# AdaLN block with linear and windowed attention: repeated waits left out, W2's last rows packed, gates in the weights, more of the linear attention on VectorE

**Profile.** How to read it: one execution, slowest core, us unless ns; L and a number is a source line. 1 busy time by engine, 2 the same in 40 slices (tenths; PEclk the granted TensorE clock), 3 DMA queues, 4 the chain that set the end, 5 groups by cost and what they waited for, 6 DMA issues and landing times.

```text
span 446.7 us, 10231 instructions; the slowest of 8 cores (440.4 to 446.7 us)
## 1 busy us (share of the span) xinstructions
PE 403.5 (90%) x3426; PEld 330.4 (74%) x3426; DVE 307.1 (69%) x973; ACT 278.1 (62%) x677; POOL 320.1 (72%) x331
## 2 busy tenths in 40 slices
PE   1888789969999999999999999999999999996776
PEld 1544557756777788888989888877798778885675
DVE  2288886766878796786677586788958697545230
ACT  3335463557667574868795578497778577864330
POOL 3028999999799988888965667987973859516322
PEclk9998989979999999999999999999999999999885
DMA  7760110020122000300110112010000000000100
GB/s 152 250 188 1 50 47 27 23 63 6 61 63 55 7 3 2 105 9 2 54 48 7 33 33 94 26 65 7 7 8 1 8 7 14 8 7 0 55 12 23
DMA packets 15555, 18.24 MB, mean 41 GB/s; under 512 B 4044, under 2 KB 11664, under 8 KB 15248
## 3 DMA queue, kind: packets, MB, share of 16 engines
q1 hardware_dynamic: 15504, 17.59, 13.8%
HBM read 15.48 MB, written 1.05 MB: 37 GB/s over the span
## 4 chain that ended last, share of the span: by engine, by line
PE 70%; POOL 7%; ACT 5%; DVE 5%; issue 5%; DMA 4%; SPq 2%; POOLq 0%; DVEq 0%; ACTq 0%
PE bank L559 26%; PE bank L758 11%; PE bank L566 11%; PE bank L734 6%; PE bank L717 5%; PE bank L550 4%; DMA BA<-in_ba 2%; PE bank L651 2%; PE bank L634 1%; DMA xs<-X 1%; POOL WKQV_low L1330 1%; SPq L533 1%; DMA xs<-ZERO 1%; PE bank L684 1%; POOL sm L1304 1%
## 5 line engine op out<-in xcount | busy, mean ns | idle before, releaser
L1354 POOL TENSOR_TENSOR probs<-probs,share_of 128x512 f32<-128x512 f32 x64 | 66.4, 1048 | 34.6 <-DVE share_of L1182 34.5
L918 ACT ACTIVATE probs<-probs,negmax 128x256 f32<-128x256 f32 x128 | 63.6, 501 | 14.7 <-DVE negmax L1172 14.5
L1341 POOL TENSOR_TENSOR rnorm<-clamped,HALF 128x8 f32<-128x8 f32 x32 | 53.7, 1682 | 4.0 <-DVE clamped L1159 3.6
L758 PE MATMUL bank<-zT_high,W_high 128*128 128x256 f32 x176 | 49.8, 283 | 0.0
L758 PE MATMUL bank<-zT_low,W_high 128*128 128x256 f32 x176 | 48.8, 277 | 0.0
L758 PE MATMUL bank<-zT_high,W_low 128*128 128x256 f32 x176 | 48.8, 277 | 0.0
L1172 DVE CUSTOM_DVE_ANT_0 probs<-bank,MASK 128x256 f32<-128x256 f32 x112 | 42.1, 421 | 3.2 <-issue 3.2
L559 PE MATMUL bank<-WKQV_high,xT_high 128*128 128x512 f32 x96 | 42.8, 446 | 0.8 <-DVE negmax L1172 0.5
L566 PE MATMUL bank<-IDENT,probs 128*128 128x128 f32 x256 | 38.4, 280 | 4.2 <-POOL probs L1354 2.3
L559 PE MATMUL bank<-WKQV_low,xT_high 128*128 128x512 f32 x96 | 38.1, 397 | 0.0
L559 PE MATMUL bank<-WKQV_high,xT_low 128*128 128x512 f32 x96 | 38.1, 397 | 0.0
(11 more groups left out here) (173 smaller groups left out, 1195.9 us busy)
## 6 DMA issues: line engine op xcount, KB each, us to landing
staged<-in_w SPq DMA_DIRECT2D x6, 640.0 KB
staged<-in_wqkv SPq DMA_DIRECT2D x6, 512.0 KB
ROT<-in_rotary SPq DMA_DIRECT2D x2, 1024.0 KB, 8.7
X<-in_x SPq DMA_DIRECT2D x8, 128.0 KB, 5.5
staged<-in_wo SPq DMA_DIRECT2D x8, 128.0 KB
out_x<-X SPq DMA_DIRECT2D x8, 128.0 KB, 1.7
xs<-X SPq DMA_DIRECT2D x16, 56.0 KB, 1.9
WA<-in_waT SPq DMA_DIRECT2D x1, 512.0 KB, 6.4
```

Source lines behind the costliest of these rows:

```text
L758: mm = nc.tensor.matmul(held(pair, key)[:, k * 2 * P:(k + 1) * 2 * P], W1[a][:, c, at:at + P], zT[b][:, c], start=(c == 0 and i == 0), sto ...
L918: ins = nc.scalar.activation(rows, rows, ACT.Exp, scale=-1.0, bias=negmax[:, h:h + 1], accum_out=den[:, h:h + 1])
L1341: G.tensor_tensor(rnorm[q][:], clamped[q][:], HALF[:].to_broadcast((P, LH)), ALU.pow).then_inc(done[f"root_{key}"], 1)
L1354: G.tensor_tensor(probs, probs, share_of[:, h:h + 3:2].unsqueeze(2).to_broadcast((P, 2, 2 * WINDOW)), ALU.mult).then_inc(done[f"share{b}"], 1)
```

**Old kernel.**

| | us |
|---|---|
| time, median of 3 runs | 447.79 (446.09 to 448.14) |
| profiled execution, its own time | 448.53 |
| span of its slowest core | 446.7 (the eight: 440.4 to 446.7) |
| PE busy | 403.5 (90%), weight loads 330.4 (74%) |
| DVE busy | 307.1 (69%) |
| ACT busy | 278.1 (62%) |
| POOL busy | 320.1 (72%) |

**Task.**

```python
mod = (silu(c) @ wmod).reshape(6, 256)             # sa, ca, ga, sb, cb, gb
ga, gb = (sign * maximum(abs(.), 0.25) for each)
h = layernorm(x) * (1 + ca) + sa
x = x + ga * linear_attention(h)                    # 16 heads of 16, elu+1 features, causal, then Wo and bo
h = layernorm(x) * (1 + cb) + sb
y = h
for l in range(2):                                  # DEPTH
    q, k, v = split(shift_token(y) @ wqkv[l])       # 8 heads of 64
    q, k = rotary_xpos(l2norm(q) * qs, l2norm(k) * ks)
    y = y + local_attention(q, k, v) @ wo[l]        # window 128, this block and the one before
    z = layernorm(shift_token(y)) * lg + lb
    a, g = split(z @ w1[l] + b1[l])                 # 682 wide each
    y = y + (a * gelu(g)) @ w2[l] + b2[l]
x = x + gb * y
```

**Patch.**

- The waits in `after` and `claim` go through `wait`, which leaves one out if the same engine has already waited for that semaphore at that count or higher, or has already waited for a later step of the same producing engine.
- W2's last 42 rows are loaded twice, into partitions 0 to 41 and 64 to 105 of the last chunk; the high part of the hidden rows lies in the first and the low part in the second, so that the last chunk takes two matmuls where it took three (and adds low*low).
- The gate ga is multiplied into Wo of the linear attention once, and gb into W2 of the last layer once. b2, gb and the residual x1 of the last layer are now brought into X before the result of W2 is added, and not after.
- `a_x1` adds the PSUM bank to X on DVE (before, a_gate on DVE multiplied and a_x1 on POOL added). The second norm is two passes on DVE; before, it was one on DVE and two on POOL.
- All four causal masks of a tile are applied by DVE from PSUM, and the ScalarE copies for them are gone (COPIED = 0).
- The tables ORDER and BANK are new throughout: the same kinds of steps in another order, on other banks.

```diff
-COPIED = 2
+COPIED = 0
...
-LOADS_OF = {"k": 1, "q": 1, "v": 1, "wo": 4, "w1_0": 2, "w1_1": 2, "nw": 2}
+LOADS_OF = {"k": 1, "q": 1, "v": 1, "wo": 4, "w1_0": 2, "w1_1": 2, "nw": 3}
...
 ORDER = {
     "SP":
...
     "PE":
...
-     "narrow:14 narrow:15",
...
     "ACT":
...
     "DVE":
...
     "POOL":
...
 }
...
 BANK = {
...
 }
 
...
+WITHIN = ("rotate_q", "f_hid_high", "f_hid_low", "f_gelu0", "f_gelu1", "f_gelu2")
+RAISES = {"rotate_q": ["add_q_done"]}
+
+
+def places():
+
+    at = {}
+    for engine in ("PE", "ACT", "DVE", "POOL"):
+        for place, (step, n) in enumerate(tiles_in_order(engine)):
+            keys = [f"{FILLS[step][-1]}_filled"] if step in FILLS else []
+            for name in keys + RAISES.get(step, []) + ([f"{step}_done"] if step in SIGNALS and step not in WITHIN else []):
+                at[name, n + 1] = (engine, place)
+    return at
+
+
+PLACE = places()
...
+        waited, reached = {}, {}
+
+        def wait(eng, signal, count):
+
+            if waited.get((eng, signal.name), 0) >= count:
+                return
+            waited[eng, signal.name] = count
+            producer, place = PLACE.get((signal.name, count), (None, 0))
+            if producer is not None:
+                if reached.get((eng, producer), -1) > place:
+                    return
+                reached[eng, producer] = place
+            eng.wait_ge(signal, count)
+
         def after(eng, signal, tile, back=0):
 
             if tile.n + 1 - back > 0:
-                eng.wait_ge(signal, tile.n + 1 - back)
+                wait(eng, signal, tile.n + 1 - back)
 
         def claim(pe, tile, key):
 
             if BEFORE[key, tile.n] is not None:
                 old, n = BEFORE[key, tile.n]
-                pe.wait_ge(done[DRAINED_BY[old]], n + 1)
+                wait(pe, done[DRAINED_BY[old]], n + 1)
...
                 if key == "nw":
                     load(to[:, 0:HC - 1], w2[l, 0:FULL].rearrange("(c p) n -> p c n", p=P), pieces_loaded)
-                    load(to[0:LAST, HC - 1], w2[l, FULL:HID], pieces_loaded)
+                    for half in range(2):
+                        load(to[half * LD:half * LD + LAST, HC - 1], w2[l, FULL:HID], pieces_loaded)
...
             def store(tile):
                 if tile.l == DEPTH - 1:
-                    sp.wait_ge(done["finish"], 2 * tile.t + 2)
+                    after(sp, done["add_f"], tile)
                     sp.dma_start(out[tile.t], X[tile.t][:]).then_inc(stored, 16)
...
             def a_out(tile):
                 if tile.n == 0:
-                    pe.wait_ge(rows_loaded, 16 * ROW_LOADS)
+                    pe.wait_ge(gated_weights, 1)
                 after(pe, done["a_keep_o"], tile)
                 project(tile, "awo", [oaT[:, c] for c in range(KC)], [WOA[:, c] for c in range(KC)], D)
...
+                claim(pe, tile, "nw")
+                own = slice(tile.n % 2 * P, (tile.n % 2 + 1) * P)
+                for m in range(HC):
+                    if m % 2 == 0 and tile.n % 2 == 0:
                         pe.wait_ge(done["f_hid_low"], tile.n // 2 * (HC // 2) + m // 2 + 1)
-
-                own = slice(tile.n % 2 * P, (tile.n % 2 + 1) * P)
-                rows = [slice(0, P if m < HC - 1 else LAST) for m in range(HC)]
-                project_split(tile, "nw", [[part[rows[m], m, own] for part in hid] for m in range(HC)],
-                              [[part[rows[m], m] for part in W2] for m in range(HC)], D, hid_ready)
+                    for a, b in ((0, 0), (0, 1), (1, 0)) if m < HC - 1 else ((0, 0), (0, 1)):
+                        mm = nc.tensor.matmul(held(tile, "nw")[:, 0:D], hid[a][:, m, own], W2[b][:, m], start=(m == 0 and a == b),
+                                              stop=(m == HC - 1 and b == 1))
+                mm.then_inc(filled["nw"], 1)
...
                     else:
                         act.wait_ge(filled[key], l * TILES)
+                if tile.n == DEPTH * len(PIECES) - 1:
+                    act.wait_ge(gated_weights, 2)
                 to, raw = piece(key, 0)
                 copy(to, raw).then_inc(done["w_high"], 1)
...
             def hid_high(pair):
                 if pair.n > 0:
                     act.wait_ge(filled["nw"], 2 * pair.n)
+                else:
+                    copy(hid[0][:, HC - 1].rearrange("p (a t) -> p a t", a=2), ZERO[:].unsqueeze(1).to_broadcast((P, 2, P))).then_inc(hid_cleared, 1)
                 for g in range(HC // 2):
                     after(act, done[f"f_gate{g}"], pair)
-                    two = slice(2 * g, 2 * g + 2)
-                    copy(hid[0][:, two], gated_hid[:, two]).then_inc(done["f_hid_high"], 1)
+                    if g < HC // 2 - 1:
+                        ins = copy(hid[0][:, 2 * g:2 * g + 2], gated_hid[:, 2 * g:2 * g + 2])
+                    else:
+                        copy(hid[0][:, 2 * g], gated_hid[:, 2 * g])
+                        act.wait_ge(hid_cleared, 1)
+                        ins = copy(hid[0][0:LAST, HC - 1], gated_hid[0:LAST, HC - 1])
+                    ins.then_inc(done["f_hid_high"], 1)
...
-            def a_gate(tile):
+            def a_x1(tile):
                 after(dve, filled["awo"], tile)
-                after(dve, done["a_x1"], tile, back=1)
-                V.tensor_tensor(gated[:], held(tile, "awo")[:, 0:D], GATE_A, ALU.mult).then_inc(done["a_gate"], 1)
+                after(dve, done["a_pre"], tile)
+                V.tensor_tensor(x1[tile.t][:], X[tile.t][:], held(tile, "awo")[:, 0:D], ALU.add).then_inc(done["a_x1"], 1)
 
             def a_stats2(tile):
                 after(dve, done["a_x1"], tile)
                 moments_of(tile, 1, x1[tile.t][:])
 
             def a_norm2(tile):
+                dve.wait_ge(done["a_keep_rows"], 1)
+                after(dve, done["a_meanvar2"], tile)
+                V.scalar_tensor_tensor(out=X[tile.t][:], in0=x1[tile.t][:], scalar=a_meanvar[1][:, 0:1], in1=SCALE_B,
+                                       op0=ALU.subtract, op1=ALU.mult).then_inc(done["a_norm2"], 1)
+
+            def a_mod(tile):
+                after(dve, done["a_norm2"], tile)
                 after(dve, done["a_root2"], tile)
-                V.tensor_scalar(X[tile.t][:], x1[tile.t][:], a_meanvar[1][:, 0:1], a_rstd[1][:], ALU.subtract,
-                                ALU.mult).then_inc(done["a_norm2"], 1)
+                V.scalar_tensor_tensor(out=X[tile.t][:], in0=X[tile.t][:], scalar=a_rstd[1][:], in1=SHIFT_B,
+                                       op0=ALU.mult, op1=ALU.add).then_inc(done["a_mod"], 1)
...
             def hid_low(pair):
                 for g in range(HC // 2):
                     dve.wait_ge(done["f_hid_high"], pair.n * (HC // 2) + g + 1)
-                    two = slice(2 * g, 2 * g + 2)
-                    V.tensor_tensor(hid[1][:, two], gated_hid[:, two], hid[0][:, two].bitcast(F32), ALU.subtract).then_inc(done["f_hid_low"], 1)
+                    own = slice(2 * g, 2 * g + 2 if g < HC // 2 - 1 else HC - 1)
+                    ins = V.tensor_tensor(hid[1][:, own], gated_hid[:, own], hid[0][:, own].bitcast(F32), ALU.subtract)
+                    if g == HC // 2 - 1:
+                        ins = V.tensor_tensor(hid[0][LD:LD + LAST, HC - 1], gated_hid[0:LAST, HC - 1], hid[0][0:LAST, HC - 1].bitcast(F32),
+                                              ALU.subtract)
+                    ins.then_inc(done["f_hid_low"], 1)
...
-            def a_x1(tile):
-                after(pool, done["a_gate"], tile)
-                after(pool, done["a_pre"], tile)
-                G.tensor_tensor(x1[tile.t][:], gated[:], X[tile.t][:], ALU.add).then_inc(done["a_x1"], 1)
-
-            def a_mod(tile):
-                after(pool, done["a_norm2"], tile)
-                G.tensor_tensor(X[tile.t][:], X[tile.t][:], SCALE_B, ALU.mult).then_inc(done["a_scaled"], 1)
-                after(pool, done["a_scaled"], tile)
-                G.tensor_tensor(X[tile.t][:], X[tile.t][:], SHIFT_B, ALU.add).then_inc(done["a_mod"], 1)
+            def a_scale_wo(tile):
+                pool.wait_ge(rows_loaded, 16 * ROW_LOADS)
+                pool.wait_ge(done["a_keep_rows"], 1)
+                G.tensor_tensor(WOA[:], WOA[:], GATE_A.unsqueeze(1).to_broadcast((P, KC, D)), ALU.mult).then_inc(gated_weights, 1)
...
-                G.tensor_tensor(X[tile.t][:], X[tile.t][:], B2[:, tile.l * D:(tile.l + 1) * D], ALU.add).then_inc(done["add_b2"], 1)
-
-            def finish(tile):
-                if tile.l == DEPTH - 1:
-                    after(pool, done["add_f"], tile)
-                    G.tensor_tensor(X[tile.t][:], X[tile.t][:], GATE_B, ALU.mult).then_inc(done["finish"], 1)
-                    pool.wait_ge(done["finish"], 2 * tile.t + 1)
-                    G.tensor_tensor(X[tile.t][:], X[tile.t][:], x1[tile.t][:], ALU.add).then_inc(done["finish"], 1)
+                if tile.l < DEPTH - 1:
```

(67 more changed lines are left out.)

**Forecast.** TensorE was taken to bound the long middle, with gaps; 2.1 us for matmuls, 1.5 for the last store, 4 for gaps and 1 for waits summed to 8.6 us, for 439 us, range 431 to 447.

**Effect.** The kernel now needs 7.7% less time.

| | us |
|---|---|
| before, median of 4 runs on the same chip | 447.97 |
| changed, median of 4 runs | 413.36 (412.71 to 413.97) |
| ratio | 0.923 (95% interval 0.920 to 0.927) |
| profiled execution of the changed kernel, its own time | 413.36 |
| span of its slowest core | 411.6 (the eight: 407.3 to 411.6) |

The account below looks back on a forecast made before the run.

Parts of the forecast that it names:

- TensorE has 13.2 us of gaps between 20 and 110 us, and a third of them is won: 4 us.: Long middle, 20 to 110 us: TensorE idle 13.2 us in 90, a third counted as won, 4 us.
- The row of 0.90: Profile row for the second stretch of 20 to 110 us: TensorE's clock at 0.90, GpSimd busy 47.4 of 50 us.
- GpSimd loses some 38 us, VectorE gains 14 and stays below full.: Nearly all linear attention: GpSimd loses 16 masks and 24 passes; VectorE gains 16 masks and one pass a tile.
- the strongest way to the other side: Linear attention waits for VectorE; TensorE's gaps grow some 7 us, other gains are eaten: 451 us; chance of slower 0.08.
- 16 matmuls fewer are 2.1 us.: 16 narrow steps, 17 matmuls instead of 18: 14 at 0.117 us and 2 at 0.248 us, 2.1 us on the path.
- Two GpSimd passes less ahead of the last store: 1.5 us.: Kernel end: two GpSimd passes of 0.72 us and a hop no longer stand between last add and store, 1.5 us.
- The repeated waits are worth 1 us.: Waits left out: about 1 us, since most waits of TensorE are hidden behind running matmuls.
- The issue gap of 0.07 us: Small gap of 0.07 us in the end chain, from which the waits' worth of about 1 us was estimated.

**Why the prediction was wrong: right in direction, the linear attention's gaps sized from busy time.**

What was measured first: the change took the kernel from 448.0 to 413.4 us (ratio 0.923, 0.920 to 0.927), where 439 us had been forecast in a range of 431 to 447.

The main cause of the outcome is the linear attention, the first 145 us of the kernel before. Its steps that had been on GpSimd are on VectorE, and the fixed lists of all engines are laid out anew for that; together they keep TensorE supplied. Between 20 and 110 us TensorE gets through 735 matmuls instead of 537 and keeps the full clock, where it had 0.96 and 0.90. Of the 35 us between the two spans 20 are won by the time the first 100 us of TensorE's work are done. As far as was tried the two halves work only together. The new work in the old order and banks took 466.2 us (ratio 1.039), and the old work in the new order and banks 460.6 and 462.4 us, both slower than before. With the changed kernel as the start, putting two of four masks back on GpSimd gave 441.7 us, or 434 us with the masks as early in the lists as the scores allow, and putting only the second norm's scale and shift back gave 424 us. In all of these mixed kernels the moved steps were put into finished lists by the times of a trace; no list was laid out anew, so the sizes hold for these lists only. Of the 15 us behind the linear attention the packed rows of W2 are 4.8 us, and the shorter end 1.5 us; the rest was not taken apart. Some 2 to 3 us of the 35 are the slowest core's own: by the medians of the two dies the spans shrink by 32.9 and 32.4 us, and that core was at 1.2 GHz for its last 14 us before.

Step by step:

- **"TensorE has 13.2 us of gaps between 20 and 110 us, and a third of them is won: 4 us."** This is the step that failed; the stretch gave about 20 us by the end of the linear attention. It took the busy time as a measure of what can be won. A matmul of 256 columns is shown as busy for 0.28 us, but in a dense stretch one starts every 0.117 us, so a gap of less than 0.16 us between two of them isn't seen as idle at all. And at the low clock the same four matmuls are busy twice as long (0.85 us from start to start instead of 0.43). TensorE's busy time in the stretch was 76.8 us for 537 matmuls and is 88.2 us for 735: 15% more busy time for 37% more matmuls. Their spacing against a dense stretch would have shown the room: with each kind at its distance from start to start in the changed kernel, TensorE did 63 us of work in those 90 us, so some 26 us were open, and the changed kernel does 80 us of work there. The third was a guess on top.
- **The clock was read and then not priced.** The row of 0.90 stood in the prediction. On the slowest core of before three stretches at 1.2 GHz, 13.7 us together, lie ahead of 110 us, behind gaps of 0.9 to 2.2 us; they are worth at most 6.8 us. With the gaps they are gone from the changed kernel. A core with the same gaps but 10.2 us less at 1.2 GHz was 4.0 us quicker over the same matmuls.
- **"GpSimd loses some 38 us, VectorE gains 14 and stays below full."** VectorE did stay below full, with 83.8 of 90 us. The totals were off: over the whole kernel GpSimd lost 30.6 us (the two passes that now gate the weights give it 4.8 us back) and VectorE gained 5.0 (among others the pass that normalizes x first went from 0.735 to 0.417 us; why was not tested). Above all, GpSimd's load was treated as a sum. What counts is that its steps stand on the way from one tile to the next: with the second norm's two passes back on GpSimd (11.7 us of work), TensorE waited 6.7 us for what they write, and the kernel took 10.5 us more. A mask took 1.275 us on GpSimd behind a copy of 0.60 us on ScalarE, and takes 0.681 us on VectorE without a copy. The Trainium skill ("GPSIMD Engine Reference", Key points) says that GpSimd can't access PSUM and that VectorE is about twice as fast in elementwise work; on the speed the trace agrees, 0.681 against 1.275 us.
- **"VectorE, at some 82 of 90 us and in a fixed new order, becomes the engine that is waited for", the strongest way to the other side, 451 us.** In the changed kernel VectorE did come to 83.8 us, and between 20 and 150 us TensorE waited 1.0 us for it. The waits came with the old lists: with them the new work took 466.2 us, with TensorE waiting for VectorE's masks and queries, though VectorE was busy for only 68 us. The prediction treated the order as something that can only lose. It had no term for what it can win, although every row of the two tables was new.
- **"16 matmuls fewer are 2.1 us."** The mechanism was right, the size was not: undoing the packing cost 4.8 us (418.2 against 413.4 us). The price of 0.117 us was that of a full matmul among its like. The matmuls that went were 42 rows high, and three of the distances around them were 0.21 to 0.22 us instead of 0.12: from 128 rows into 42, to the one behind, and back to 128. At the end the sum was low in another way: it took 0.248 us for a matmul as given, and the last 34 took 5.82 us where 36 had taken 8.92, in part because the slowest core spent less of it at 1.2 GHz. On the change of shape the Trainium skill ("TensorEngine Tiling (Array Packing)", Key Properties) says that changing the tiling mode drains TensorE. The longer distances fit that; whether 42 rows are another mode in its sense no run here shows.
- **"Two GpSimd passes less ahead of the last store: 1.5 us."** Right. From the start of the last add to the end of the span it was 4.1 us and is 2.6 us.
- **"The repeated waits are worth 1 us."** Small, as said, and perhaps low: put back into the changed kernel they cost 3.0 us by the times (416.4 us) and 2.1 us by the ratios, whose intervals overlap; left out of the kernel before they gave a ratio of 0.997 (0.994 to 1.001), which cannot be told from nothing. Putting them back meant 346 more semaphore instructions on TensorE and 369 on VectorE, so one of TensorE's cost at most some 9 ns, an estimate from 3.0 / 346. The issue gap of 0.07 us that the forecast leaned on stands in front of a GpSimd pass and says nothing of TensorE's queue.

What adds up: masks 21 to 28 us, second norm 10.5, packing 4.8, waits 2 to 3 and the last store 1.5 are together more than the 34.4 us, so the parts aren't independent. Each is what the finished kernel loses without it. What stays open is how the gain of the linear attention divides between the shorter way of a step and GpSimd's load, and what the old work would take in lists laid out for it anew; that was not tried. Nor was it tried how much a finished list loses by any disturbance at all, so a part of what the mixed kernels lost may be that.

**What to carry to other kernels.**

Measure the room of a stretch by the number of matmuls that it starts against the spacing of a dense stretch, and not by idle time: 13 us of idle time stood for some 26 us of room, of which the change took 16 in the same 90 us. Where engines go through fixed lists, a step that moves to another engine has to be judged together with the lists: the same change was worth -34 us with lists made for it and +18 us without. And when a short last chunk leaves the array part empty, filling its rows with the other product saves the matmul and the changes of shape, here 4.8 us where the matmuls alone had been priced at 2.1.

**What the runs showed of the hardware that was not expected.**

- Around matmuls of 42 rows among such of 128 rows (256 columns, full clock) three starts come about 0.1 us later than the usual 0.12 us: into the short ones 0.21 us, to the one behind 0.22, back out 0.21. 16 such steps were worth 4.8 us with the matmul saved.
- Gaps of 2.2 us in TensorE's work at 61 and at 93 us were each followed by a stretch at 1.2 GHz, of 3.4 and 6.8 us, on the slowest core of the kernel before; on another core the second of the same two gaps, at 91 us, was followed by none. Without the gaps there was no such stretch in the first 380 us of the changed kernel, on any core.
